# Attention scores from two fp32r parts in the row halves of the array instead of six bf16 parts

**Trace summary.** How to read it: one execution, slowest core, us unless ns; L and a number is a source line. 1 busy time by engine, 2 the same in 40 slices (tenths; PEclk the granted TensorE clock), 3 DMA queues, 4 the chain that set the end, 5 groups by cost and what they waited for, 6 DMA issues and landing times.

```text
span 303.6 us, 5277 instructions
## 1 busy us (share of the span) xinstructions
PE 257.4 (85%) x1742; PEld 148.1 (49%) x1744; DVE 208.9 (69%) x334; ACT 173.8 (57%) x254; POOL 109.0 (36%) x188
## 2 busy tenths in 40 slices
PE   2999999979889999997998969997978894398561
PEld 2888888857544434442443433444232583265110
DVE  3557999957887667663575754764497407989993
ACT  5459999400076566662565654656369902657752
POOL 1000002230443444333244440443164394467971
PEclk9999999999999999996899997999799998979655
DMA  6772000486167666685377558847415822000122
GB/s 206 207 229 86 0 1 1 55 143 116 16 93 104 89 91 96 104 117 73 56 107 103 79 86 117 198 82 116 157 26 158 298 63 101 0 0 36 62 80 103
DMA packets 18769, 29.26 MB, mean 96 GB/s; under 512 B 4416, under 2 KB 4928, under 8 KB 18752
## 3 DMA queue, kind: packets, MB, share of 16 engines
q1 hardware_dynamic: 18752, 29.05, 47.8%
HBM read 11.80 MB, written 2.23 MB: 46 GB/s over the span
## 4 chain that ended last, share of the span: by engine, by line
PE 49%; SPq 18%; DVE 12%; DMA 10%; issue 4%; ACT 4%; POOL 1%; DVEq 0%; POOLq 0%
PE slot L369 15%; PE pv L444 8%; PE slot L429 7%; SPq L264 6%; PE slot L410 6%; SPq L252 5%; PE pv L369 5%; SPq L251 4%; DMA qr<-negrows 4%; PE mt L369 3%; PE slot L412 2%; DMA kr<-slots_k 2%; DVE negmax L751 2%; DVE z L889 2%; PE slot L513 2%
## 5 line engine op out<-in xcount | busy, mean ns | idle before, releaser
L751 DVE TENSOR_REDUCE negmax<-slot 128x2 f32<-128x1024 f32 (+2 forms) x96 | 97.9, 1045 | 52.5 <-PE slot L412 52.3
L591 ACT ACTIVATE probs<-slot 128x1024 f32<-128x1024 f32 (+1 forms) x96 | 83.9, 884 | 60.3 <-PE slot L429 60.1
L987 POOL TENSOR_SCALAR_AFFINE_SELECT probs<-probs 128x512 f32<-128x512 f32 x64 | 42.0, 658 | 90.3 <-ACT probs L591 90.2
L410 PE MATMUL slot<-kr,qr 96*128 96x512 bf16 (+3 forms) x256 | 61.5, 307 | 4.4 <-DMA kr<-slots_k 3.2
L429 PE MATMUL slot<-qr,kr 99*128 99x512 bf16 (+3 forms) x256 | 52.5, 309 | 8.6 <-DMA qr<-negrows 6.6
L444 PE MATMUL pv<-probs,v_ring 128*32 128x128 f32 (+3 forms) x512 | 49.9, 467 | 2.2 <-ACT pv_sb L613 1.6
L412 PE MATMUL slot<-mask,ident 128*128 128x128 bf16 x256 | 49.4, 222 | 0.0
L429 PEld LDWEIGHTS slot<-qr,kr 99*128 99x128 bf16 x256 | 16.8, 97 | 48.0 <-DVE negmax L751 23.7
L410 PEld LDWEIGHTS slot<-kr,qr 96*128 96x128 bf16 x256 | 25.4, 99 | 22.0 <-issue 6.9
L412 PEld LDWEIGHTS slot<-mask,ident 128*128 128x128 bf16 x256 | 25.6, 100 | 4.4 <-issue 1.1
L369 PE MATMUL slot<-x_hi,w_hi 128*128 128x512 f32 x48 | 19.6, 409 | 5.6 <-DVE x_lo L700 5.6
(11 more groups left out here) (134 smaller groups left out, 418.4 us busy)
## 6 DMA issues: line engine op xcount, KB each, us to landing
qr<-slots_q SPq DMA_DIRECT2D x32, 192.0 KB, 5.1
kr<-slots_k SPq DMA_DIRECT2D x32, 192.0 KB, 5.5
raw<-in_xT SPq DMA_DIRECT2D x8, 256.0 KB, 3.5
outsum<-pv_sb SPq DMA_DIRECT2D x32, 64.0 KB, 3.7
outsum<-recips SPq DMA_DIRECT2D x8, 256.0 KB
xb<-in_x SPq DMA_DIRECT2D x1, 2048.0 KB, 10.1
out<-res SPq DMA_DIRECT2D x8, 256.0 KB, 2.0
raw<-in_WqT SPq DMA_DIRECT2D x4, 256.0 KB, 3.0
```

What stands on the lines that cost most here:

```text
L410: nc.tensor.matmul(o[:, 0:width], qr[r][0:RB, hh, b * L + i * P:b * L + (i + 1) * P], kr[r][0:RB, hh, b * L:b * L + width], start=True, st ...
L591: nc.scalar.activation(o, a, ACT.Exp).then_inc(exp_done, 1)
L751: nc.vector.tensor_reduce(negmax[r % 2][:, s0:s0 + ns, i], a, AX.X, ALU.max, negate=True).then_inc(max_done, 1)
L987: nc.gpsimd.affine_select(out=v, in_=v, compare_op=ALU.is_ge, fill=0.0, base=0, pattern=[[0, S4], [1, P]], channel_multiplier=-1).then_inc ...
```

**Old kernel.**

| what | profile before |
|---|---|
| profiled execution, its span | 303.6 us |
| PE busy | 257.4 us (85%) |
| PE weight loads | 148.1 us (49%) |
| DVE busy | 208.9 us (69%) |
| ACT busy | 173.8 us (57%) |
| POOL busy | 109.0 us (36%) |
| DMA queue q1, share of 16 engines | 47.8%, 18752 packets, 29.05 MB |
| chain that ended last | PE 49%, SPq 18%, DVE 12%, DMA 10% |

**Computes.**

```python
q = (x @ Wq.T + bq).reshape(b, l, h, hd).transpose(0, 2, 1, 3)
k = (x @ Wk.T + bk).reshape(b, l, h, hd).transpose(0, 2, 1, 3)
v = (x @ Wv.T + bv).reshape(b, l, h, hd).transpose(0, 2, 1, 3)
scores = jnp.einsum('bhqd,bhkd->bhqk', q, k) / math.sqrt(hd)
causal = jnp.tril(jnp.ones((l, l), bool))
scores = jnp.where(causal, scores, -jnp.inf)
att = jax.nn.softmax(scores, axis=-1)
out = jnp.einsum('bhqk,bhkd->bhqd', att, v)
out = out.transpose(0, 2, 1, 3).reshape(b, l, d)
return out @ Wo.T + bo
```

**Change tried.** Queries and keys are kept as two fp32r parts in three slots: hi, hi, lo for the queries and hi, lo, hi for the keys. A head has 48 rows of contraction (51 with the maxima) instead of 96 (99). The ring's buffers hold head 0 of the pair from row 0 and head 1 from row 64, and the products of the two heads are issued in turn into two PSUM banks. The mask is added by two products per sequence, each of 64 rows and 64 columns, in place of one of 128 rows and 128 columns. The scale of the scores moves from the queries into the exponential. The split after the projections is one pass of ScalarE and one of VectorE per tile instead of two and four. The maxima are carried in fp32r rows and go into the ring by two transfers instead of one.

```diff
-NB = 6
+NB = 3
 RB = NB * HD
 RM = 3
+HALF = P // GH
...
-Q_HI, Q_MID, Q_LO = (3, 4, 5), (1, 2), (0,)
-K_HI, K_MID, K_LO = (0, 2, 4), (1, 3), (5,)
+Q_HI, Q_LO = slice(0, 2), 2
+K_HI, K_LO = slice(0, 3, 2), 1
 
 
 def unit(u):
 
-    return [(3, 0, 2, 512), (3, 2, 2, 512), (2, 0, 2, 384), (2, 2, 2, 384), (1, 0, 4, 256), (0, 0, 4, 128)][u]
+    return [(3, (0,), 512), (3, (1,), 512), (2, (0,), 384), (2, (1,), 384), (1, (0, 1), 256), (0, (0, 1), 128)][u]
...
-        slots_q = at("slots_q", [P, KC, NB, T], BF16, 0)
-        slots_k = at("slots_k", [P, KC, NB, T], BF16, 48 * KB)
+        slots_q = at("slots_q", [P, KC, NB, T], F32R, 0)
+        slots_k = at("slots_k", [P, KC, NB, T], F32R, 48 * KB)
...
+        qr = [at(f"qr{r}", [P, T], F32R, ring_at[r] * KB) for r in range(4)]
+        kr = [at(f"kr{r}", [P, T], F32R, (ring_at[r] + 4) * KB) for r in range(4)]
...
                 for hh in range(GH):
-                    p0 = (GH * r + hh) * HD
-                    sp.dma_start(qr[r][0:RB, hh, :], slots_q[p0:p0 + HD, m, :, :]).then_inc(staged[r], 16)
-                    sp.dma_start(kr[r][0:RB, hh, :], slots_k[p0:p0 + HD, m, :, :]).then_inc(staged[r], 16)
+                    p0, to = (GH * r + hh) * HD, HALF * hh
+                    sp.dma_start(qr[r][to:to + RB, :].bitcast(F32),
+                                 slots_q[p0:p0 + HD, m, :, :].bitcast(F32)).then_inc(staged[r], 16)
+                    sp.dma_start(kr[r][to:to + RB, :].bitcast(F32),
+                                 slots_k[p0:p0 + HD, m, :, :].bitcast(F32)).then_inc(staged[r], 16)
 
             def set_rows(n, r):
 
                 sp.wait_ge(mt_copied, n + 1)
-                sp.dma_start(qr[r][RB:RB + RM, :, :], negrows[:, :]).then_inc(rows_set[r], 16)
+                for hh in range(GH):
+                    of = slice(hh * RM * B * KC, (hh + 1) * RM * B * KC)
+                    sp.dma_start(qr[r][HALF * hh + RB:HALF * hh + RB + RM, :].bitcast(F32),
+                                 negrows[of, :].bitcast(F32)).then_inc(rows_set[r], 16)
...
-                for n in range(ns):
-                    s = s0 + n
-                    hh, b = s // B, s % B
-                    o = dst[:, n, :] if ns == 2 else dst[:, n * width // 512, (n * width) % 512:(n * width) % 512 + width]
-                    nc.tensor.matmul(o[:, 0:width], qr[r][0:RB, hh, b * L + i * P:b * L + (i + 1) * P],
-                                     kr[r][0:RB, hh, b * L:b * L + width], start=True, stop=False)
-                    mm = nc.tensor.matmul(o[:, width - P:width], ident[:, :], mask[:, :], start=False, stop=True)
+                for n, b in enumerate(bs):
+                    for hh in range(GH):
+                        rows_of = slice(HALF * hh, HALF * hh + RB)
+                        nc.tensor.matmul(dst[:, hh, n * width:(n + 1) * width],
+                                         qr[r][rows_of, b * L + i * P:b * L + (i + 1) * P],
+                                         kr[r][rows_of, b * L:b * L + width], start=True, stop=False,
+                                         skip_group_check=True)
+                    for c in range(2):
+                        for hh in range(GH):
+                            half = slice(HALF * hh, HALF * (hh + 1))
+                            at_col = (n + 1) * width - P + HALF * c
+                            mm = nc.tensor.matmul(dst[:, hh, at_col:at_col + HALF], picks[half, c, :], mask[half, c, :],
+                                                  start=False, stop=(c == 1), skip_group_check=True)
                 mm.then_inc(s_ready, 1)
 
             def scores_t(n, r, u, max_before, last):
 
-                i, s0, ns, width = unit(u)
+                i, bs, width = unit(u)
                 j = 3 - i
                 if u == 0:
-                    pe.wait_ge(rows_set[r], 4 * (n - r) + 16)
+                    pe.wait_ge(rows_set[r], 8 * (n - r) + 32)
                 pe.wait_ge(max_done, max_before)
                 if last:
                     pe.wait_ge(exp_done, UNITS * n + u - 2)
                 dst = slot[(2 * u + 1) % 3]
-                for c in range(ns):
-                    s = s0 + c
-                    hh, b = s // B, s % B
-                    o = dst[:, c, 0:width] if ns == 2 else dst[:, c * width // 512, (c * width) % 512:(c * width) % 512 + width]
-                    mm = nc.tensor.matmul(o, kr[r][0:RB + RM, hh, b * L + j * P:b * L + (j + 1) * P],
-                                          qr[r][0:RB + RM, hh, b * L + j * P:(b + 1) * L], start=True, stop=True)
+                for c, b in enumerate(bs):
+                    for hh in range(GH):
+                        rows_of = slice(HALF * hh, HALF * hh + RB + RM)
+                        mm = nc.tensor.matmul(dst[:, hh, c * width:(c + 1) * width],
+                                              kr[r][rows_of, b * L + j * P:b * L + (j + 1) * P],
+                                              qr[r][rows_of, b * L + j * P:(b + 1) * L], start=True, stop=True)
                 mm.then_inc(t_ready, 1)
...
-                    if n >= 4:
-                        act.wait_ge(parts_done, n - 3)
-                    bias, scale = (bias_qs, HD ** -0.5) if blk < 2 else (bias_k, 1.0)
-                    slots, h = ((slots_q, slice(3, 6)), (slots_k, slice(0, 6, 2)))[blk // 2]
+                    slots, h, bias = ((slots_q, Q_HI, bias_q), (slots_k, K_HI, bias_k))[blk // 2]
                     src = banks[4 * (blk % 2) + t]
 
                     nc.scalar.activation(slots[:, t, h, (blk % 2) * L:(blk % 2 + 1) * L],
-                                         src.unsqueeze(1).broadcast_to([P, 3, L]), ACT.Identity,
-                                         bias=bias[:, t:t + 1], scale=scale).then_inc(part_hi, 1)
-                    nc.scalar.activation(full[n % 4][:, :], src, ACT.Identity,
-                                         bias=bias[:, t:t + 1], scale=scale).then_inc(full_ready, 1)
+                                         src.unsqueeze(1).broadcast_to([P, 2, L]), ACT.Identity,
+                                         bias=bias[:, t:t + 1]).then_inc(part_hi, 1)
...
+                nc.scalar.activation(o, a, ACT.Exp, scale=HD ** -0.5).then_inc(exp_done, 1)
...
-                slots, (h, m, l) = ((slots_q, (Q_HI, Q_MID, Q_LO)), (slots_k, (K_HI, K_MID, K_LO)))[blk // 2]
+                slots, h, l, bias = ((slots_q, 0, Q_LO, bias_q), (slots_k, 0, K_LO, bias_k))[blk // 2]
                 c = slice((blk % 2) * L, (blk % 2 + 1) * L)
                 for t in range(4):
                     n = 4 * blk + t
-                    f = full[n % 4][:, :]
-                    dve.wait_ge(full_ready, n + 1)
-                    nc.vector.tensor_tensor(f, f, slots[:, t, h[0], c], ALU.subtract).then_inc(part_rest, 1)
-                    dve.wait_ge(part_rest, n + 1)
-                    nc.vector.tensor_copy(slots[:, t, m[0], c], f).then_inc(part_mid, 1)
-                    dve.wait_ge(part_mid, n + 1)
-                    nc.vector.tensor_tensor(slots[:, t, l[0], c], f, slots[:, t, m[0], c],
-                                            ALU.subtract).then_inc(parts_done, 1)
-                    nc.vector.tensor_copy(slots[:, t, m[1], c], slots[:, t, m[0], c]).then_inc(copies_done, 1)
+                    dve.wait_ge(part_hi, n + 1)
+                    nc.vector.scalar_tensor_tensor(out=slots[:, t, l, c], in0=banks[4 * (blk % 2) + t],
+                                                   scalar=bias[:, t:t + 1], in1=slots[:, t, h, c].bitcast(F32),
+                                                   op0=ALU.add, op1=ALU.subtract).then_inc(parts_done, 1)
...
+                a = slot[(2 * u) % 3][:, :, 0:len(bs) * width].rearrange("p h (b w) -> p h b w", w=width)
+                o = negmax[r % 2][:, :, i].rearrange("p (h b) -> p h b", h=GH)[:, :, bs[0]:bs[-1] + 1]
+                nc.vector.tensor_reduce(o, a, AX.X, ALU.max, negate=True).then_inc(max_done, 1)
```

More of the change, by code:

```diff
@@ L98, in build @@
         raw = [at(f"raw{i}", [P, 512], F32, (176 + 2 * i) * KB) for i in range(4)]
-        full = [at(f"full{i}", [P, L], F32, (184 + 2 * i) * KB) for i in range(4)]
-        bias_q, bias_qs, bias_k = [at(f"bias{i}", [P, KC], F32, 192 * KB + 32 * i) for i in range(3)]
+        bias_q, bias_k = [at(f"bias{i}", [P, KC], F32, 192 * KB + 32 * i) for i in range(2)]
         bv_all = at("bv_all", [P, D], F32, 202 * KB)
-        ring_at = (128, 136, 184, 112)
-        qr = [at(f"qr{r}", [P, GH, T], BF16, ring_at[r] * KB) for r in range(4)]
-        kr = [at(f"kr{r}", [P, GH, T], BF16, (ring_at[r] + 4) * KB) for r in range(4)]
+        ring_at = (184, 128, 136, 112)
+        qr = [at(f"qr{r}", [P, T], F32R, ring_at[r] * KB) for r in range(4)]
+        kr = [at(f"kr{r}", [P, T], F32R, (ring_at[r] + 4) * KB) for r in range(4)]
         probs = [at(f"probs{r}", [P, S4 * 1280], F32, (144 + 20 * r) * KB) for r in range(2)]
@@ L122, in build @@
```

(103 more changed lines are left out.)

4 lines of the change are left out of this document (1 added, 3 removed).

**Predicted.** The prediction took TensorE as the loop's busiest engine, with VectorE's maxima, the exponentials and the transfer queue as close limits. 16 us from the loop plus 3 us from the split made 19 us saved: 286 us, range 269 to 305.

**Effect.** Change in run time: +5.2%.

The changed kernel takes 320.72 us (median of four, 319.88 to 323.1) against 305.7 us for the kernel before: slower by a ratio of 1.0524, 95% interval 1.047 to 1.0578. The page of the changed kernel: busy time per engine, then from its 40 slices TensorE's busy tenths and granted clock, and the DMA queue that SyncE feeds.

The account below looks back on a forecast made before the run.

Parts of the forecast that it names:

- If the halves work at the same time, about 2.5 us of the 5.1 go: Loop step, TensorE: of 5.1 us streaming scores, transposed scores and mask, overlapping two heads saves 2.5; fp32r loads, mask products take half.
- The queue's backlog would ease with half as many packets.: Transfer-issuing queue, busy 151.17 to 159.93 of a step ending 160.15: 4 KB rows ease it, despite one more maxima issue.
- A step loses 1.1 us, 16 us over the loop.: Steady loop: each two-head step, 8.98 us before, gets about 1.1 us shorter; over some 15 steps, 16 us.
- The way to the other side: Loop: halves don't overlap or clock falls (0.68), extra loads and masks add about 1 us a step: near 318 us; slower 0.12.
- The split after the projections, 3 us.: After the projections: one ScalarE and three VectorE passes fewer per tile, mostly hidden by TensorE's projections; saves 3 us.

**Why the prediction was wrong.**

The main cause of the outcome is TensorE's clock, which the forecast of 286 us counted as full. In the loop (80 to 240 us) the granted clock was 0.77 in the mean, 74 us at 1.2 GHz, against 0.96 and 13 us before; a step mostly at half clock took 13.40 us and one at full clock 9.41. With products that nobody reads added to the changed kernel, its loop ran at 0.88 and it took 310.23 us instead of 320.72. Why the clock falls is shown only in part. A short wait starts a fall, and the changed kernel then stays at half clock for some 17 us although TensorE is busy, where the kernel before was back after about 7. Few rows fit all of this, but no run changed the rows alone.

- *"If the halves work at the same time, about 2.5 us of the 5.1 go", and loads and mask products eat half of that.* The overlap is there: a pair of 512-column products took 0.34 us at full clock in the halves, 0.57 us when both used all rows (a bf16 pair before took 0.43). The net, 1.1 us, was sized rather well. From the first transposed product of a step to the end of the last, TensorE took 8.3 us before (119.08 to 127.42) and 7.4 us after at full clock (120.59 to 128.04), 0.9 us less. The Trainium skill (TensorEngine Tiling (Array Packing), Key Properties) says that different tiles can run weight loads and products in parallel; this trace agrees, with a factor of 1.7 for these products (0.57 to 0.34 us).
- *The queue's backlog would ease with half as many packets.* This step failed, and the one issue more was put at nothing in the sum, although the queue had been named as a close limit. Rows of 4 KB instead of 2 KB left the four transfers into the ring at 4.4 us a step (4.6 before), and the maxima cost 1.6 us instead of 0.8. At full clock the queue is taken for 9.2 of the 9.41 us of a step and the chain of waits runs through it, so that the 0.9 us saved on TensorE turned into waiting for the ring and for the maxima (1.07 and 1.16 us, up to 129.11 and 130.85 us). 1.5 us of added TensorE work a step left steps at full clock at 9.1 to 9.4 us. So nothing was gained even at full clock, 9.41 us a step against 9.08. It isn't where most of the 15 us come from: the extra transfer alone, put into the kernel before, cost 2 us (307.82 us, clock still 0.96). How short a step would be with a shorter queue stays open; issuing the maxima from ScalarE held the exponentials up and gave 335.02 us.
- *A step loses 1.1 us, 16 us over the loop.* This is the main failure: the sum counted the products at full clock throughout. With 61 us more at half clock and 4.0 us lost in a step of 13.4 us, the clock costs, as an estimate, 61 x 4.0 / 13.4 = 18 us; measured, the loop ended 13.1 us later than before.
- *The way to the other side: the thinner work lets the clock fall, near 318 us.* This is what happened, at almost that time, and it was given a chance of 0.12. But its time counted on about 1 us more a step for loads and mask products, and TensorE's work fell by 0.9 us a step at full clock, so the nearness of the time is in part luck. The condition of thinner work did come about: at full clock TensorE was busy for 8.01 of 9.41 us, against 8.90 of 9.08 before. It is not the whole of it, as the clock also stayed at half from 143 to 159 us with TensorE busy throughout. That the old loop had a clock of only 0.89 from 130 to 160 us stood in the profile and was not weighed.
- *Rows or waits?* In the changed kernel falls begin after short waits, such as the one from 140 to 142 us, where TensorE was busy for 0.21 us; the kernel before has waits like it. There TensorE was back at full clock by 147 us, within 8 us; here it stayed at half clock from about 142 to 159 us while busy. With all 128 rows in use the loop ran at 0.98, but then the heads' products no longer overlap, and it took 319.59 us with TensorE busy for 152.07 of 160 us. The kernel before with its scores cut from 96 and 99 rows to 48 ran at half clock for 284 us, with TensorE busy for 282.8 of them, and took 439.2 us instead of 304.6; but there a score product and its mask product also took 0.48 us together at full clock instead of 0.28. The Trainium skill (TensorE: Matmul & The Clock Gate, HAM oscillation) explains such falls by idle gaps between products; the profile of the run with 48 rows shows no such gap ahead of the fall, so here the measurement decides. Adding half as much work while ScalarE issued the maxima raised the clock (0.66 to 0.77) but not the speed (335.02 to 340.92 us). Fewer rows with the spacing of the products kept was not run, and how the causes share the falls of the changed kernel, in which two heads' rows are partly active at once, stays open.
- *The split after the projections, 3 us.* It became much shorter, the first transfer into the ring was issued at 44.91 us instead of 55.46, but the loop started where it did (80.89 us instead of 81.43), because the projections of the values keep TensorE busy up to there. The 3 us were not there to be had.

**What to carry to other kernels.**

Both kernels here whose products were cut to about 50 rows ran at a lower clock, also where TensorE stayed busy: read the granted clock of the stretch beside the busy share, and where a change thins TensorE's work, sum the forecast at both levels. In an experiment that is to change one thing, compare the starts of the products too, not only their number. Before sizing what a faster engine gives, look at what else fills the step: here a queue that was busy for 8.8 of 9.0 us could not follow. An experiment that moves issues to another engine adds them to that engine's order; look first at what comes behind them there.

**What the runs showed of the hardware that was not expected.**

- With 48 rows of contraction, one head after the other, TensorE ran at 0.50 from 90 to 374 us while the profile shows it busy for 282.8 of these 284 us; with 96 and 99 rows and the same columns the loop had 0.96.
- In bf16 at full clock a 512-column score product of 48 rows and a 128-column mask product of 128 rows behind it took 0.48 us together; with a score product of 96 rows it was 0.28 us.
- Added products of 128 rows, about 1.5 us a step, made a kernel faster by 10.5 us (320.72 to 310.23 us).
- Halving the number of packets of a transfer, at the same bytes, left the time that its issue took on the queue unchanged (1.81 us for the fourth one of a step, 1.82 us before).
